# Sorting networks over a graph's neighbours: 36 gathered columns in 7 groups in place of 43 in 8

## The chip, the cores and the metric

The program runs on the 8 NeuronCores of one Trainium2 chip, one graph on each core, with no traffic between the cores. The metric is the device time in microseconds (us) of the slowest core. A core has TensorE (PE; its weight loads are PEld), VectorE (DVE), ScalarE (ACT), GpSimd (POOL) and SyncE (SP), which issues the DMAs here.

## What is computed

Each graph has 1024 nodes with 64 features. The features are layer-normalised and clipped at zero (h). Nodes with more than 10 neighbours lose some of them. Every node then takes, feature by feature, the quantiles 0.25, 0.5 and 0.75 of h over its neighbours and itself, weighed 0.25, 0.5, 0.25; h plus that goes through two dense layers and is added to x.

```python
h = jnp.maximum(_layernorm(x, axis=-1), 0.0)
adj_d = _dilate_adj(adj, mask)                       # thinned neighbour lists, with self
agg = _weighted_nanquantile_agg(h, adj_d > 0)        # sorted over neighbours, per feature
hid = jax.nn.relu(jnp.einsum('bnc,ch->bnh', h + agg, W1) + b1)
y = jnp.einsum('bnh,ho->bno', hid, W2) + b2
return x + y * mask[..., None]
```

## The kernel before, in words

**Tiles and classes.** The adjacency rows come in by eight DMAs of 512 KB. The nodes are then ordered by degree, so that 8 tiles of 128 places hold nodes of falling degree. CLASSES names, for tiles that are treated alike, (first tile, tiles, slots): class 0 is tile 0 with 14 neighbour slots, class 1 tile 1 with 7, class 2 tiles 2 and 3 with 5, class 3 tile 4 with 4, class 4 tiles 5 and 6 with 3, class 5 tile 7 with 2. A place that has fewer neighbours than its tile has slots leaves the upper slots empty (zero features, which sort as absent).

**Gathering.** A column is one slot of one tile: for its 128 places the 64 features of the neighbour in that slot. A row of 128 neighbour keys is spread over all partitions (the key row), VectorE compares it with the node numbers of each of the 8 node tiles (next_gather_hot, L862; ScalarE does five of them for group 1), and TensorE multiplies these one-hot matrices with h split in three bf16 parts (gather, L1562): 8 x 3 = 24 matmuls of 128x64 a column. All columns of a group share one PSUM bank and one one-hot instruction per node tile. ScalarE copies the group out of PSUM into the arena that the sorting works on (take_gathered, L1349 with a scale that zeroes removed neighbours, L1353 without). GROUPS lists (class, first slot, last slot).

**Key rows.** Groups 0, 1, 6 and 7 get theirs by matmuls (broadcast_row) and a ScalarE copy (rows, L1284). Groups 2 to 5 get them by DMA from turned_rows in DRAM (L567, class_rows). The rows of groups 6 and 7 need the final lists (kept_keys), and are made between the node tiles of gather(2). place_row, needed for putting results back in node order, is one more such DMA (L571); SP issues it once the first of these late rows has been copied.

**Order of the work.** Every engine runs its own list in program order, written out by hand; engines meet only at semaphores. TensorE: gather(0), move_own, gather(1) ... gather(5) with sum_class(3) and sum_class(4) between, then gather(6) with hidden_layer(0) and last_layer(0) inside it, gather(7), sum_class(2), sum_class(1), unplace_batch(0) and so on, until sum_top (L1603 to L1612) and the last unplacing. VectorE: the one-hots of a group, then a sort (sort_layer, L1018 maxima and L1026 minima), in turn; class 0 (TOP) is sorted last, then weigh_top. sort_layer(k) waits at its first layer for `evacuated` of every group that holds columns of class k (groups_of). ScalarE: take_gathered, unplace_tiles (two passes of 1024 columns a tile, L1387 and L1391), weight_matrices (L1361), sums_of, hidden_of (L1397) and take_part in a hand-written row. GpSimd weighs and sums classes 3 and 4 (L709 to L722) after their sorts, and is what sum_class(3) and sum_class(4) wait for. HOT_BUFFERS is 4: the one-hots of group g wait for gather(g - 4), and gather(g) waits until group g - 3 has been copied out of its bank.

A flag is raised, and a general path taken, if a node has more neighbours than the slots hold.

## Time and profile before

| | us |
|---|---|
| median of 3 runs | 104.5 |
| lowest, highest | 103.78, 105.7 |
| the profiled execution | 102.72 |
| span of its slowest core (core 2) | 101.0 |
| spans of the 8 cores | 98.1, 98.8, 101.0, 100.9, 98.4, 99.0, 99.8, 99.9 |
| busy on core 2: PE, DVE, ACT, POOL | 84.2, 77.3, 64.0, 21.4 |

A span is the time from a core's first to its last instruction; the profiled execution's own time is 1.72 us above the longest span. Busy time of TensorE holds pipelined matmuls, so its rows overlap: where a row's start is subtracted from the next row's start, that is the time that the work took. In the timeline each row is start, length, engine, line, operation, operands, count, and in brackets idle time just before it with what ended it.

### The profile page before, as it was taken

To read this page: it belongs to the slowest core of one execution; us is meant where nothing else is said; L and a number is where in the kernel's file an instruction comes from. 1 tells how busy PE (TensorE), PEld (TensorE's weight loads), DVE (VectorE), ACT (ScalarE), POOL (GpSimd) and SP (SyncE) were. 2 spreads that over 40 slices of the span, in tenths; PEclk is the share of its full clock that TensorE was granted. 3 is DMA by queue.
4 is the path that set the end of the run, shared out by engine and by line. 5 is a ranking of instruction groups with operands and counts; after the bars stand their busy time and mean duration, and the time that the engine had idled before them with its cause. 6 is when DMAs were issued, how large, how long until landed. Compare 5 with 4: busy or idle time off the path is not lost.

```text
span 101.0 us, 4153 instructions; the slowest of 8 cores (98.1 to 101.0 us)
## 1 busy us (share of the span) xinstructions
PE 84.2 (83%) x1740; PEld 70.3 (70%) x1740; DVE 77.3 (77%) x296; ACT 64.0 (63%) x150; POOL 21.4 (21%) x76
## 2 busy tenths in 40 slices
PE   0191897588999999999999999929999999999900
PEld 0170354254568999999999988728999987788900
DVE  1594089899989989999599999999955999930320
ACT  5026788609448999829739999983818693684000
POOL 7995694530000000000631920000000000000000
PEclk9999679999999999999999999996799999999996
DMA  2999999200000520006450000000000000000030
GB/s 41 219 248 292 318 315 361 79 0 3 6 0 14 109 69 6 0 6 71 95 97 0 6 0 6 6 0 0 0 6 0 6 0 0 0 10 0 6 106 17
DMA packets 2931, 6.37 MB, mean 63 GB/s; under 512 B 796, under 2 KB 1372, under 8 KB 2908
## 3 DMA queue, kind: packets, MB, share of 16 engines
q1 hardware_dynamic: 2908, 6.05, 23.0%
q8 instruction: 16, 0.26, 1.0%
q14 instruction: 7, 0.06, 0.2%
HBM read 5.51 MB, written 0.54 MB: 60 GB/s over the span
## 4 chain that ended last, share of the span: by engine, by line
PE 43%; ACT 19%; DMA 18%; DVE 10%; SPq 4%; issue 1%; DVEq 0%; ACTq 0%
DMA adj_in_sb<-in_adj 13%; PE ps L1562 9%; PE ps L1673 5%; DMA place_row<-turned_rows 5%; PE ps L1593 4%; ACT signs L1391 4%; SPq L555 4%; ACT arena L1349 4%; PE ps L1487 4%; PE ps L1641 3%; PE ps L1522 3%; ACT diag L1361 3%; DVE adj_in_sb L862 2%; PE ps L1501 2%; ACT off_place L1387 2%; ACT off_row L1387 2%
## 5 line engine op out<-in xcount | busy, mean ns | idle before, releaser
L1562 PE MATMUL ps<-h_parts,adj_in_sb 128*128 128x64 bf16 x576 | 19.4, 197 | 0.0
L1562 PEld LDWEIGHTS ps<-h_parts,adj_in_sb 128*128 128x128 f16 x576 | 18.8, 101 | 0.6 <-DVE adj_in_sb L862 0.5
L1018 DVE TENSOR_TENSOR arena<-arena 128x256 f32<-128x256 f32 (+5 forms) x45 | 14.2, 337 | 3.0 <-ACT arena L1353 2.2
L1562 PE MATMUL ps<-h_parts,gather_hot 128*128 128x64 bf16 x456 | 14.0, 193 | 0.0
L1562 PEld LDWEIGHTS ps<-h_parts,gather_hot 128*128 128x128 f16 x456 | 13.6, 98 | 0.2 <-issue 0.2
L1256 ACT ACTIVATE signs<-adj_in_sb,below 128x1024 f16<-128x1024 f32 x8 | 9.2, 1148 | 7.1 <-DMA adj_in_sb<-in_adj 7.0
L1026 DVE TENSOR_TENSOR arena<-arena 128x256 f32<-128x256 f32 (+5 forms) x42 | 13.6, 340 | 0.0
L1472 PE MATMUL ps<-eyes,ones_h 128*128 128x256 f16 x53 | 9.2, 328 | 4.6 <-POOL key_rows L621 4.6
L1472 PEld LDWEIGHTS ps<-eyes,ones_h 128*128 128x128 f16 x53 | 5.9, 120 | 7.1 <-POOL key_rows L621 4.6
L709 POOL TENSOR_TENSOR weighed<-arena,wgt 128x64 f32<-128x64 f32 (+1 forms) x8 | 2.6, 361 | 31.3 <-DVE wgt L996 27.5
L1361 ACT ACTIVATE diag<-ident,wgt 128x128 f32<-128x128 f32 x27 | 8.3, 395 | 0.0
L862 DVE TENSOR_SCALAR gather_hot<-class_rows,node_key 128x896 f16<-128x896 f16 (+1 forms) x16 | 6.1, 450 | 1.2 <-DMA class_rows<-turned_rows 1.2
L1375 ACT ACTIVATE y_parts<-ps 128x192 bf16<-128x192 f32 (+1 forms) x9 | 2.6, 294 | 6.1 <-PE ps L1641 3.7
L1349 ACT ACTIVATE arena<-ps,kept 128x64 f32<-128x64 f32 x29 | 6.4, 318 | 0.0
L862 DVE TENSOR_SCALAR adj_in_sb<-key_row,node_key 128x896 f16<-128x896 f16 x16 | 6.1, 456 | 0.0
L1522 PE MATMUL ps<-h_parts,onehot 128*128 128x64 bf16 x192 | 5.9, 193 | 0.0
L1522 PEld LDWEIGHTS ps<-h_parts,onehot 128*128 128x128 f16 x192 | 5.7, 98 | 0.1
L1673 PE MATMUL ps<-y_parts,signs 128*128 128x64 bf16 x168 | 5.7, 193 | 0.0
L1387 ACT ACTIVATE off_place<-place_row,place_key 128x1024 f16<-128x1024 f16 x4 | 4.6, 1150 | 1.8 <-DMA place_row<-turned_rows 1.8
L1673 PEld LDWEIGHTS ps<-y_parts,signs 128*128 128x128 f16 x168 | 5.3, 98 | 0.5 <-issue 0.3
L1462 PE MATMUL ps<-key_rows,ones_h 2*128 2x512 f16 x4 | 1.5, 384 | 4.2 <-ACT signs L1256 4.2
L1593 PE MATMUL ps<-diag,arena 128*64 128x128 f32 x40 | 5.0, 273 | 0.0
(214 smaller groups left out, 161.8 us busy)
## 6 DMA issues: line engine op xcount, KB each, us to landing
adj_in_sb<-in_adj SPq DMA_DIRECT2D x8, 512.0 KB, 10.1
class_rows<-turned_rows SPq DMA_DIRECT2D x1, 416.0 KB, 5.2
x_sb<-in_x SPq DMA_DIRECT2D x1, 256.0 KB, 2.9
...
class_rows<-turned_rows SPq DMA_DIRECT2D x1, 64.0 KB, 5.3
```

The source lines that it names most:

```text
L862: note(nc.vector.tensor_scalar(like_keys(g, hot_buffers[g % HOT_BUFFERS][:, t, 0:n * P]), keys_of(g), node_key[:, t:t + 1], None, ALU.is_e ...
L1018: firsts.append(larger and note(nc.vector.tensor_tensor(exchange_at(k, m, c, larger), exchange_at(k, m, c, first), exchange_at(k, m, c, se ...
L1026: last = note(nc.vector.tensor_tensor(exchange_at(k, m, c, smaller), exchange_at(k, m, c, first), exchange_at(k, m, c, second), ALU.min), ...
L1256: act.activation(signs[:, t, :], adj_in_sb[:, t, :], ACT.Sign, bias=below[:, 0:1], accum_out=acc[:, t:t + 1]).then_inc(signed, 1)
L1349: last = act.activation(wires(k)[:, s, t, :], gathered_ps[bank_of[g]][:, j, :], ACT.Copy, scale=kept[:, r0 + t, s:s + 1])
L1361: last = act.activation(diag[:, diag_no(k, t, r), :], ident[:, :], ACT.Copy, scale=wgt[:, r0 + t, r:r + 1])
L1387: act.activation(off_row[i][:, :], place_row[:, :], ACT.Abs, bias=place_key[:, r:r + 1], scale=-1.0).then_inc(off_row_ready, 1)
L1472: nc.tensor.matmul(busy_ps[bank], ones_h[:, :], eyes[:, 0:2, :], start=True, stop=True)
L1522: last = nc.tensor.matmul(own_ps[stage][:, r, :], onehot[:, t, r * P:(r + 1) * P], h_parts[:, t, part, :], start=(t, part) == (0, 0), stop ...
L1562: last = nc.tensor.matmul(gathered_ps[bank_of[g]][:, j, :], hot[:, t, j * P:(j + 1) * P], h_parts[:, t, part, :], start=(t, j, part) == (0 ...
L1593: last = nc.tensor.matmul(into, G[:, where[i], t, :], diag[:, diag_no(k, t, i), :], start=False, stop=i == ranks - 1, skip_group_check=True)
L1673: last = nc.tensor.matmul(out_ps[half][:, t, :], unplace[:, r, node * P:(node + 1) * P], y_parts[:, r, part, :], start=(n, t, r, part) == ...
```

## The change

Slots that only few places of a tile fill are no longer gathered as whole columns. What used to be 43 columns in 8 groups becomes 36 in 7. In one of them, PACKED (group 3, 4 columns), each column is cut into blocks of places: BLOCKS lists (column, first place, places, class, tile, slot), so that column 0 holds slot 7 of class 0 for its first 96 places and slot 9 for 32 places, and so on; column 3 also holds slots 10 to 13 of class 0 for 8 places each. PACKED's key row is made from the final lists by 12 narrow broadcasts, late_row(0). ScalarE copies the seven blocks to their slots without a scale, and the four smallest to the tile `small`, from where four DMAs of 8 partitions take them to the arena, since they end on other partitions than they start. GpSimd zeroes the blocked slots at the start. The capacity flag now compares with what each place can hold.

With that the order changes: late rows are made in gather(1) and gather(3); group 2's rows (5 in place of 13) and those of groups 4 and 5 come by DMA, the latter after own_moved 1 in place of gathered_sum 2; place_row follows the first late row, which is now earlier in ScalarE's list; unplace_tiles(0) is split; hidden_layer(0) and last_layer(0) stand in the last group, 6.

```diff
-    GROUPS = [(3, 0, 4), (4, 0, 3), (2, 0, 3), (2, 3, 5), (1, 0, 7), (5, 0, 2), (0, 0, 7), (0, 7, 14)]
-    EARLY = 6
+    PACKED = 3
+    GROUPS = [[(3, 0, s) for s in range(4)],
+              [(4, 0, s) for s in range(3)] + [(4, 1, s) for s in range(2)],
+              [(2, 0, s) for s in range(5)],
+              [None] * 4,
+              [(2, 1, s) for s in range(4)] + [(5, 0, 0)],
+              [(1, 0, s) for s in range(6)],
+              [(0, 0, s) for s in range(7)]]
...
+    BLOCKS = [(0, 0, 96, 0, 0, 7), (0, 96, 32, 0, 0, 9), (1, 0, 64, 0, 0, 8), (1, 64, 64, 2, 1, 4),
+              (2, 0, 64, 4, 1, 2), (2, 64, 64, 5, 0, 1), (3, 0, 64, 1, 0, 6)]
+    SMALL_COLUMN, SMALL_AT, SMALL_ROWS, SMALL_SLOTS = 3, 64, 8, [10, 11, 12, 13]
+    UNUSED = (3, 96, 32)
...
+    PLACED_ROWS = {2: [(16, 5)], 4: [(24, 4), (56, 1)], 5: [(8, 6)]}
+    EARLY_KEYS = [0, 1]
+    MASKED = [0, 1, 2, 4, 5]
...
-    groups_of = {k: [g for g, (j, s0, s1) in enumerate(GROUPS) if j == k] for k in range(NK)}
+    groups_of = {k: [g for g, group in enumerate(GROUPS)
+                     if any(c and c[0] == k for c in group) or g == PACKED and any(b[3] == k for b in BLOCKS)]
+                 for k in range(NK)}
...
-            for k, r in ROW_TILES.items():
-                if k == 1:
-                    sp.wait_ge(gathered_sum, 2)
-                n = (CLASSES[k][1] - 1) * SHORT + CLASSES[k][2]
-                sp.dma_start(class_rows[k][:, 0:n, :].rearrange("p r m -> p (r m)"),
-                             turned_rows[r * SHORT:r * SHORT + n, :].rearrange("r m -> (r m)").partition_broadcast(P)
-                             ).then_inc(rows_in[k], 16)
+            for g, pieces in PLACED_ROWS.items():
+                if g == 4:
+                    sp.wait_ge(own_moved, 1)
+                at = 0
+                for r, n in pieces:
+                    sp.dma_start(placed_rows[g][:, at:at + n, :].rearrange("p r m -> p (r m)"),
+                                 turned_rows[r:r + n, :].rearrange("r m -> (r m)").partition_broadcast(P)
+                                 ).then_inc(rows_in[g], 16)
+                    at += n
...
+            sp.wait_ge(small_out, 1)
+            for i, slot in enumerate(SMALL_SLOTS):
+                sp.dma_start(wires(TOP)[0:SMALL_ROWS, slot, 0, :],
+                             small[i * SMALL_ROWS:(i + 1) * SMALL_ROWS, :]).then_inc(small_in, 16)
...
+            blocked = sorted({(k, t, s) for _, _, _, k, t, s in BLOCKS if k != TOP})
+            pool.memset(wires(TOP)[:, 7:CLASSES[TOP][2], :, :], 0.0).then_inc(arena_clear, 1)
+            for k, t, s in blocked:
+                pool.memset(wires(k)[:, s, t, :], 0.0).then_inc(arena_clear, 1)
...
-                note(nc.vector.tensor_copy(flags[:, 2, 0:1], L4[:, CLASSES[TOP][2]:CLASSES[TOP][2] + 1]))
+                note(nc.vector.tensor_tensor(all_flags[:, 3 * T:3 * T + LIST], L4, over_slots[:, :], ALU.mult))
...
-                dve.wait_ge(*last)
-                note(nc.vector.tensor_copy(kept_keys[:, 0, :], lists[:, 0, :]), late_keys_ready)
+                dve.wait_ge(*listed[0])
+                note(nc.vector.tensor_copy(kept_keys[:, :, :], lists[:, :, :]), late_keys_ready)
...
+                    if k == TOP:
+                        dve.wait_ge(small_in, 16 * len(SMALL_SLOTS))
...
             gather_hot_through(2)
-            sort_together([(3, 0)], {0: [quantile_places], 1: [rank_distances]})
+            quantile_places()
+            rank_distances()
             gather_hot_through(3)
+            sort_together([(3, 0)])
             rank_weights()
             gather_hot_through(4)
             sort_together([(4, 0)])
             gather_hot_through(5)
             read_flags()
-            gather_hot_through(7)
+            gather_hot_through(6)
             sort_together([(2, 0)])
...
+                gathered = gathered_ps[bank_of[g]]
+                if g == PACKED:
+                    act.wait_ge(arena_clear, 1 + len([b for b in BLOCKS if b[3] != TOP]))
+                    a = SMALL_AT
+                    act.activation(small[:, :], gathered[a:a + 32, SMALL_COLUMN, :], ACT.Copy).then_inc(small_out, 1)
+                    for j, a, rows_, k, t, slot in sorted(BLOCKS, key=lambda b: b[3] == TOP):
+                        last = act.activation(wires(k)[0:rows_, slot, t, :], gathered[a:a + rows_, j, :], ACT.Copy)
...
             take_gathered(0)
+            rows(LATE, LATE + 1)
             take_own(1)
+            take_gathered(1)
             act.wait_ge(dist_ready, 1)
             act.activation(dist[:, :, :, :], dist[:, :, :, :], ACT.Abs).then_inc(tent_step, 1)
             act.wait_ge(tent_step, 1)
             for q in range(3):
                 last = act.activation(tent[:, :, q, :], dist[:, :, q, :], ACT.Relu, bias=share3[:, q:q + 1], scale=-1.0)
             last.then_inc(tents_ready, 1)
-            take_gathered(1)
-            rows(LATE, LATE + 2)
-            rows(LATE + 2, len(ROW_BANKS))
             take_gathered(2)
-            unplace_tiles(0)
+            rows(LATE + 1, len(ROW_BANKS))
+            unplace_tiles(0, 1)
             take_gathered(3)
+            unplace_tiles(1, 1)
+            take_gathered(4)
             act.wait_ge(weights_ready, 1)
             weight_matrices(2)
-            take_gathered(4)
             take_gathered(5)
             act.wait_ge(weights_in, 64)
             sums_of(0)
             unplace_tiles(2)
             hidden_of(0)
             take_part(0, 0)
-            take_gathered(6)
             weight_matrices(1)
             take_part(0, 1)
             take_part(0, 2)
-            take_gathered(7)
+            take_gathered(6)
...
+                if what == PACKED:
+                    for column, first, places, k, t, slot in BLOCKS:
+                        broadcast(kept_keys, CLASSES[k][0] + t, slot, column, first, places)
+                    for j, slot in enumerate(SMALL_SLOTS):
+                        broadcast(kept_keys, 0, slot, SMALL_COLUMN, SMALL_AT + j * SMALL_ROWS, SMALL_ROWS)
+                    broadcast(kept_keys, 0, SMALL_SLOTS[-1], *UNUSED).then_inc(rows_ready, 1)
+                    return
...
-            gather(1)
 
             def late_row(i):
                 if i == 0:
                     pe.wait_ge(late_keys_ready, 1)
                 broadcast_row(LATE + i)
 
-            gather(2, {1 + 2 * i: lambda i=i: late_row(i) for i in range(len(ROW_BANKS) - LATE)})
-            gather(3)
+            gather(1, {5: lambda: late_row(0)})
+            gather(2)
+            gather(3, {1: lambda: late_row(1), 4: lambda: late_row(2)})
             gather(4)
             sum_class(3)
             gather(5)
...
             nc.tensor.matmul(flag_ps, flag_row[:, 1:2], flag_row[:, 0:1], start=True, stop=True).then_inc(flag_sum, 1)
             pe.wait_ge(weights_in, 64)
             pe.wait_ge(rows_out, len(ROW_BANKS))
-            gather(6, {4: lambda: hidden_layer(0), 7: lambda: last_layer(0)})
-            gather(7, {1: lambda: subtract_part(0, 0), 5: lambda: subtract_part(0, 1)})
+            gather(6, {1: lambda: hidden_layer(0), 4: lambda: last_layer(0), 7: lambda: subtract_part(0, 0)})
+            subtract_part(0, 1)
```

On VectorE, at the sort of class 4 (the first row with evacuated1), before:

```order
L996 TENSOR_REDUCE wgt<-tent 128x96 [waits tents_ready]
L862 TENSOR_SCALAR gather_hot<-class_rows,node_key 128x896 [waits gathered_sum,rows_in1]
L862 TENSOR_SCALAR gather_hot<-class_rows,node_key 128x896 x7
L1018 TENSOR_TENSOR arena<-arena 128x256 [waits evacuated1,own_wired]
L1026 TENSOR_TENSOR arena<-arena 128x256
L1018 TENSOR_TENSOR arena<-arena 128x256 [waits dve_step]
L1026 TENSOR_TENSOR arena<-arena 128x256
L1018 TENSOR_TENSOR arena<-arena 128x128 [waits dve_step]
L1026 TENSOR_TENSOR arena<-arena 128x128
L862 TENSOR_SCALAR gather_hot<-class_rows,node_key 128x256 [waits gathered_sum,rows_in5]
L862 TENSOR_SCALAR gather_hot<-class_rows,node_key 128x256 x7
```

and now:

```order
L1020 TENSOR_REDUCE wgt<-tent 128x96 [waits tents_ready]
L885 TENSOR_SCALAR gather_hot<-placed_rows,node_key 128x640 [waits gathered_sum,rows_in4]
L885 TENSOR_SCALAR gather_hot<-placed_rows,node_key 128x640 x7
L1044 TENSOR_TENSOR arena<-arena 128x256 [waits evacuated3,evacuated1,own_wired]
L1052 TENSOR_TENSOR arena<-arena 128x256
L1044 TENSOR_TENSOR arena<-arena 128x256 [waits dve_step]
L1052 TENSOR_TENSOR arena<-arena 128x256
L1044 TENSOR_TENSOR arena<-arena 128x128 [waits dve_step]
L1052 TENSOR_TENSOR arena<-arena 128x128
L885 TENSOR_SCALAR gather_hot<-placed_rows,node_key 128x768 [waits gathered_sum,rows_in5]
L885 TENSOR_SCALAR gather_hot<-placed_rows,node_key 128x768 x7
```

The sort of class 4 now also waits for evacuated3, the copy of PACKED out of PSUM, and the one-hots of group 5 (six columns where there were two) stand behind it.

On ScalarE, from the copy of group 2 to that of group 4 (arena<-ps is a copy out of PSUM, signs and off_place belong to unplace_tiles), before:

```order
L1349 ACTIVATE arena<-ps,kept 128x64 [waits gathered_sum]
L1349 ACTIVATE arena<-ps,kept 128x64 x5
L1387 ACTIVATE off_place<-place_row,place_key 128x1024 [waits places_in,top_moved]
L1387 ACTIVATE off_row<-place_row,place_key 128x1024
L1391 ACTIVATE signs<-off_place,ones_f 128x1024 [waits off_row_ready]
L1391 ACTIVATE signs<-off_row,ones_f 128x1024 [waits off_row_ready]
L1349 ACTIVATE arena<-ps,kept 128x64 [waits gathered_sum]
L1349 ACTIVATE arena<-ps,kept 128x64 x3
L1361 ACTIVATE diag<-ident,wgt 128x128 [waits weights_ready]
L1361 ACTIVATE diag<-ident,wgt 128x128 x9
```

and now:

```order
L1318 ACTIVATE key_row<-ps 128x384 [waits rows_ready]
L1426 ACTIVATE off_place<-place_row,place_key 128x1024 [waits places_in,top_moved]
L1430 ACTIVATE signs<-off_place,ones_f 128x1024 [waits off_row_ready]
L1381 ACTIVATE small<-ps 32x64 [waits arena_clear,gathered_sum]
L1383 ACTIVATE arena<-ps 64x64 x4
L1383 ACTIVATE arena<-ps 96x64
L1383 ACTIVATE arena<-ps 32x64
L1383 ACTIVATE arena<-ps 64x64
L1426 ACTIVATE off_place<-place_row,place_key 128x1024 [waits scalar_unplace_ready]
L1430 ACTIVATE signs<-off_place,ones_f 128x1024 [waits off_row_ready]
```

The eight copies of group 3 (rows L1381 and L1383) stand behind one tile of unplacing and in front of the other, and that first tile waits for place_row (places_in).

On TensorE, from gather(4) to last_layer(0), before:

```order
L1562 MATMUL ps<-h_parts,gather_hot 128x64 x168
L1585 MATMUL ps<-ident,rest 64x128
L1562 MATMUL ps<-h_parts,gather_hot 128x64 x48
L1585 MATMUL ps<-ident,rest 64x128 x2
L1745 MATMUL ps<-flag_row 1x1
L1562 MATMUL ps<-h_parts,adj_in_sb 128x64 x105
L1622 MATMUL ps<-layers_sb,w1s 128x384
L1562 MATMUL ps<-h_parts,adj_in_sb 128x64 x63
L1639 MATMUL ps<-b_parts,ones_h 128x64
```

and now:

```order
L1611 MATMUL ps<-h_parts,gather_hot 128x64 x120
L1634 MATMUL ps<-ident,rest 64x128
L1611 MATMUL ps<-h_parts,gather_hot 128x64 x144
L1634 MATMUL ps<-ident,rest 64x128 x2
L1794 MATMUL ps<-flag_row 1x1
L1611 MATMUL ps<-h_parts,adj_in_sb 128x64 x42
L1671 MATMUL ps<-layers_sb,w1s 128x384
L1611 MATMUL ps<-h_parts,adj_in_sb 128x64 x63
L1688 MATMUL ps<-b_parts,ones_h 128x64
```

last_layer(0) (L1639, now L1688) has 369 gathering matmuls ahead of it in this stretch where it had 384, and behind it 63 in place of 168 (not in the piece).

## Rows read from the trace of the kernel before

**Rows 1.** The spans and mean granted TensorE clocks of two cores.

```profile
core 2: 101.0 us, clock 0.958
core 6: 99.8 us, clock 0.997
```

**Rows 2.** Timeline of TensorE on core 2, from gather(1) to sum_top.

```profile
39.93 4.36 PE L1562 MATMUL ps<-h_parts,gather_hot 128*128 128x64 bf16 x144
...
49.37 2.96 PE L1562 MATMUL ps<-h_parts,adj_in_sb 128*128 128x64 bf16 x96
52.17 5.06 PE L1562 MATMUL ps<-h_parts,gather_hot 128*128 128x64 bf16 x168
...
63.31 0.91 PE L1622 MATMUL ps<-layers_sb,w1s 64*128 64x384 f32 x2 [0.33 <-ACT layers_sb L1368]
...
67.93 0.20 PE L1639 MATMUL ps<-b_parts,ones_h 3*128 3x64 bf16 x1 [1.77 <-ACT layers_sb L1397]
...
75.98 0.43 PE L1588 MATMUL ps<-ident,h_own 128*64 128x128 f32 x2
...
89.63 0.43 PE L1603 MATMUL ps<-ident,h_own 128*64 128x128 f32 x2
...
91.42 0.60 PE L1612 MATMUL ps<-ident,top_part 128*64 128x128 f32 x4
```

**Rows 3.** Timeline of ScalarE on core 2, from take_own(0) to hidden_of(0).

```profile
40.08 0.20 ACT L1315 ACTIVATE h_own<-ps 128x64 f32<-128x64 f32 x1
40.18 0.20 ACT L1316 ACTIVATE arena<-ps 128x64 f32<-128x64 f32 x1
...
47.25 1.71 ACT L1284 ACTIVATE key_row<-ps 128x512 f16<-128x512 f32 x3
...
53.09 1.15 ACT L1387 ACTIVATE off_place<-place_row,place_key 128x1024 f16<-128x1024 f16 x1 [1.79 <-DMA place_row<-turned_rows]
...
57.26 0.90 ACT L1349 ACTIVATE arena<-ps,kept 128x64 f32<-128x64 f32 x4
58.05 3.03 ACT L1361 ACTIVATE diag<-ident,wgt 128x128 f32<-128x128 f32 x10
...
67.27 0.60 ACT L1397 ACTIVATE layers_sb<-ps,b1s 128x384 f32<-128x384 f32 x1
```

**Rows 4.** Timeline of VectorE on core 2, from the one-hots of group 2 on.

```profile
40.73 2.72 DVE L862 TENSOR_SCALAR adj_in_sb<-class_rows,node_key 128x768 f16<-128x768 f16 x8
...
45.99 2.19 DVE L862 TENSOR_SCALAR adj_in_sb<-class_rows,node_key 128x512 f16<-128x512 f16 x8
...
53.04 0.41 DVE L1018 TENSOR_TENSOR arena<-arena 128x256 f32<-128x256 f32 x1
...
55.03 2.76 DVE L862 TENSOR_SCALAR gather_hot<-class_rows,node_key 128x256 f16<-128x256 f16 x8
...
58.41 5.72 DVE L862 TENSOR_SCALAR adj_in_sb<-key_row,node_key 128x896 f16<-128x896 f16 x15
...
76.76 0.62 DVE L1018 TENSOR_TENSOR arena<-arena 128x448 f32<-128x448 f32 x1 [2.16 <-ACT arena L1353]
...
88.58 0.68 DVE L1052 SCALAR_TENSOR_TENSOR top_part<-arena,wgt,top_part 128x64 f32<-128x64 f32 x3
```

**Rows 5.** Timeline of GpSimd on core 2, the weighing of class 4.

```profile
55.24 1.60 POOL L709 TENSOR_TENSOR weighed<-arena,wgt 128x128 f32<-128x128 f32 x4 [3.82 <-DVE arena L1026]
```

**Rows 6.** Timeline of SP's queue on core 2, the issue of place_row.

```profile
47.89 0.32 SPq L571 DMA_DIRECT2D place_row<-turned_rows  x1
```

**Rows 7.** Timeline of TensorE on core 6, the same places as on core 2.

```profile
41.04 1.13 PE L1562 MATMUL ps<-h_parts,gather_hot 128*128 128x64 bf16 x33
...
68.12 0.20 PE L1639 MATMUL ps<-b_parts,ones_h 3*128 3x64 bf16 x1 [1.25 <-ACT layers_sb L1397]
...
74.68 0.43 PE L1588 MATMUL ps<-ident,h_own 128*64 128x128 f32 x2
```

**Rows 8.** TensorE on core 2 by windows: length, busy (count), granted clock, DMA, GB/s.

```profile
70.00:71.00 1.00, 1.00 (x24) 0.50 0.00 0
```

121 lines of the change are left out of this document (60 added, 61 removed).

## The prediction, made before the changed kernel was run

> **What bounds the kernel now.** I read first the spans and clocks of all cores, then TensorE's timeline, and last what ScalarE, VectorE and GpSimd do beside it. From gather(1) to sum_top TensorE has almost no gap on core 2: the reader should see that it waits only twice, 0.33 and 1.77 us, both times for ScalarE, in front of hidden_layer(0) and last_layer(0) [rows 2]. So the stage is TensorE's work with ScalarE as a near second. A gathering matmul takes 2.80 / 96 = 29.2 ns (49.37 to 52.17) [rows 2]; a column is 24 of them, 0.70 us. VectorE waits 2.16 us before it sorts class 0, and is done at 88.58 + 0.68 = 89.26, 2.16 us before TensorE's last pair of sum_top at 91.42 asks for it [rows 2, 4]. The cores differ: core 2 lost time to a halved clock, and ends at 101.0; core 6 starts gather(1) 1.11 us later and ends at 99.8 [rows 1, 2, 7].
>
> **What goes.** Seven columns are 168 matmuls, 4.90 us of a busy TensorE. On VectorE one group of eight one-hot instructions goes and others get narrower. That is the gross gain; what stays of it depends on whom TensorE now waits for. I walk through the new order in core 2's times, from gather(1) at 39.93 [rows 2], which ends move_own and does not move.
>
> **TensorE up to gather(4).** gather(1) has 120 matmuls, 3.50. The packed row is 12 narrow broadcasts. The 14 old ones cost 1.04 together (39.93 to 49.37 is 9.44, of which 288 gathering matmuls are 8.40), 0.074 each [rows 2]; by columns the 12 would be 0.3, by count 0.9; I take 0.5, between the two, as narrow gathering matmuls take less than these. gather(1) ends at 43.93, gather(2) at 47.43, gather(3) (96 matmuls and 7 broadcasts) at 50.75, gather(4) at 54.25, sum_class(3) at 54.65.
>
> **ScalarE and place_row.** The packed row leaves TensorE at 43.05, its copy takes some 0.55 (three such copies took 1.71) [rows 3], so SP can issue place_row at 43.6 where it did at 47.89 [rows 6]; it took 53.09 - 47.89 = 5.2 to reach ScalarE [rows 3, 6], so lands near 48.8. ScalarE's last late row comes at 49.7 and is copied at 50.2: it no longer waits 1.79 for place_row. One tile of unplacing is two of the four passes in 57.26 - 53.09 = 4.17, so 2.1, to 52.3. Then the eight copies of PACKED. A plain copy of 64 features takes 0.10 (40.08 to 40.18), one with a scale 0.20 (57.26 to 58.05 for four) [rows 3]; the new ones have no scale, so 0.8, with 1.6 as the other bound. evacuated3 is at 53.1.
>
> **The new wait.** VectorE's sort of class 4 used to start at 53.04 after the one-hots of group 4 [rows 4]. Those one-hots now end near 51.3 (five columns, 0.30 to 0.36 each, between the 0.27 of four and 0.34 of six) [rows 4], but the sort waits for evacuated3 until 53.1. Behind it stand the one-hots of group 5, which gather(5) needs. The sort took 1.99 (53.04 to 55.03), the first one-hot 0.4: gather(5) starts at 55.5, and TensorE waits 0.85. It ends at 59.7. sum_class(4) and the flag matmul bring 60.55. GpSimd starts on class 4 at 55.3 (0.2 after the sort, as at 55.24) and has been done by then [rows 4, 5].
>
> **hidden_layer(0) and last_layer(0).** ScalarE goes on from 53.1: second tile 2.1, five scaled copies 1.0, ten weight matrices 2.9, to 59.1 [rows 3]; it waits for gather(5) until 59.7, six copies 1.2, sums 0.4, two tiles 4.2, hidden_of 0.45: 65.95. TensorE has its first two node tiles of gather(6) done at 61.8 and hidden_layer(0) with 63 matmuls (2.85, from 63.31 to 67.93 - 1.77) [rows 2] at 64.65, so waits 1.3. Behind last_layer(0) only 63 matmuls are left. On core 6, whose clock stayed up, 68.12 to 74.68 is 6.56 with 168 of them [rows 7]; now 6.56 - 105 x 0.0292 = 3.5, and subtract_part(0, 1) waits 0.75 more, since seven weight matrices (2.05) stand between ScalarE's first two parts [rows 3]. sum_class(2) starts at 70.05, where it stood at 75.98: 5.9 earlier on core 2 [rows 2]. All cores get the same distance, 30.1 from gather(1); core 6 goes from 74.68 to 71.15, 3.5 earlier [rows 7].
>
> **VectorE behind it.** 55.03 to 76.76 less 2.16 is 19.57 of work [rows 4]. One eight of 7-column one-hots goes (3.05; fifteen took 5.72), the eight of group 5 grow from 2.7 to 3.2 [rows 4]: 17.05, so class 0's sort starts at 72.15, 4.6 earlier. It is done at 84.65, and TensorE wants it at 91.42 - 5.93 = 85.5: still hidden, by 0.85 where it was 2.16. From sum_class(2) to the end nothing changes. The round trip of `small` has from 52.5 to 72.15; the longest like it, place_row, took 5.2. GpSimd's clearing lies in its early idle time, the longer CAST and the wider flags add 0.1 on VectorE, in cover.
>
> **Sum.** Core 2 goes to 101.0 - 5.9 = 95.1, core 6 to 99.8 - 3.5 = 96.3 and sets the end [rows 1]. With the 1.72 around the span that is 98.0 against 102.72, a factor 0.954. The median of the three runs was 104.5, 1.7% above the profiled execution; the factor on it gives **99.7**.
>
> **A rule that speaks against it.** Eight one-hots of two columns took 2.68, 0.34 each, while GpSimd worked, and four columns 0.27 with GpSimd still [rows 4, 5]: something of GpSimd's slows them. The Trainium skill, SBUF — State Buffer, section "SBUF: two separate sides", says that VectorE's two-port operations and GpSimd take one port pair in turns, each for its whole instruction. By the rows the six-column one-hots take 0.4, by that rule up to one GpSimd instruction more each, which is the first rival below. The trace agrees that they disturb each other, and does not show by how much for six columns.
>
> **Rivals.**
> - GpSimd in the way. Each of group 5's one-hots waits for a GpSimd instruction of 1.60 / 4 = 0.4 [rows 5]: 3.2 more on VectorE, of which 0.85 is hidden, and gather(5) at 0.8 a tile instead of 0.53 stretches by 2.2. For it: the 0.34 above. Against it: 0.34 is under 0.6. It gives 96.3 + 2.3 = 98.6, so 102.1.
> - The clock halves again. On core 2 the granted clock was 0.50, the 1.2 GHz level, in 70 to 71, after TensorE had stood 1.77 [rows 2, 8], and last_layer(0) to sum_class(2) took 8.05 against 6.56 on core 6, which had stood 1.25 [rows 2, 7]. My wait of 1.3 is between, nearer to core 6's. It costs 1.5: 101.2.
> - No such waits. If ScalarE is quicker than I have it, TensorE gains until VectorE's sort of class 0 sets the end, 0.85 away: 98.8.
> - place_row lands no earlier than before, near 53.1. Then unplacing, evacuated3 and gather(5) are all 2.9 later, TensorE stands long enough for the clock to fall, and 96.3 + 2.9 + 1.5 = 100.7 makes 104.2, no change. From 53.4 on it is slower than before, microsecond for microsecond; at 55.5 it would be 106.7. Against it: the queue ahead of it moves less (group 2's 5 rows for 13) and at an earlier hour.
> - The change doesn't do what it says: a place with more neighbours than its blocks hold raises the flag, and the general path runs, far beyond any of these times. Nothing in the trace tells the counts of each place.
>
> **Numbers.** Forecast 0.47 (its own range 99.0 to 100.5), clock 0.22, GpSimd 0.08, no waits 0.12, place_row late 0.08 (0.02 of it slower), flag 0.01, and 0.02 for something slower that I don't see. Low end 98.0, 0.8 under the no-wait case; high end 102.6, above the clock and GpSimd cases, with 0.11 beyond it and some 0.05 below the low end. A measurement of this kernel can tell about 2% from no change, which is 102.4. Faster 0.86 (forecast, clock, no waits and most of GpSimd), within 2% 0.10, slower 0.04.
>
> **What would show it.** 864 gathering matmuls where there were 1032; place_row issued about 4 us earlier; VectorE waiting about 1.8 for ScalarE's L1383 before class 4's sort; TensorE waiting near 0.85 at gather(5)'s first matmul and 1.3 at last_layer(0); class 0's sort starting without a wait; sum_top never waiting for VectorE. The prediction is wrong if evacuated3 comes much after 53, if the clock is 0.50 after last_layer(0), or if sum_top waits.

## The result, and the profile after

| | before | changed |
|---|---|---|
| median | 103.52 us (20 runs) | 105.64 us (20 runs) |
| lowest, highest | 101.26, 106.09 | 103.78, 107.67 |
| ratio to before, 95% interval | | 1.0227 [1.0147, 1.0308] |
| the profiled execution | 102.72 | 106.87 |

The change makes the kernel slower by some 2%; the prediction was 99.7, with 0.86 on faster. Ratios, here and below, are formed from fast executions alone, while the profiled one (as those of e1, e4 and e18) was a slow one, with core 4 the most disturbed, so beside core 4's numbers stand those of the other cores. The spans and clocks of the changed kernel's cores, where [rows 1] had 101.0 and 99.8:

```profile
core 1: 99.9 us, clock 0.977
...
core 3: 98.8 us, clock 0.980
core 4: 105.1 us, clock 0.915
...
core 6: 101.5 us, clock 0.944
```

TensorE's timeline on core 4, the slowest, which answers to [rows 2, 7]:

```profile
41.64 2.79 PE L1611 MATMUL ps<-h_parts,gather_hot 128*128 128x64 bf16 x90
...
44.61 1.01 PE L1611 MATMUL ps<-h_parts,gather_hot 128*128 128x64 bf16 x29
48.39 0.20 PE L1611 MATMUL ps<-h_parts,gather_hot 128*128 128x64 bf16 x1 [2.78 <-issue]
48.43 5.91 PE L1611 MATMUL ps<-h_parts,adj_in_sb 128*128 128x64 bf16 x144
54.18 0.39 PE L1581 MATMUL ps<-ident_h,kept_keys 128*128 128x128 f16 x4
...
62.82 5.91 PE L1611 MATMUL ps<-h_parts,gather_hot 128*128 128x64 bf16 x144 [2.13 <-DVE gather_hot L885]
68.66 0.65 PE L1634 MATMUL ps<-ident,rest 128*64 128x128 f32 x4
...
75.13 0.20 PE L1688 MATMUL ps<-b_parts,ones_h 3*128 3x64 bf16 x1 [1.58 <-ACT layers_sb L1436]
...
76.52 3.19 PE L1611 MATMUL ps<-h_parts,adj_in_sb 128*128 128x64 bf16 x63
79.52 0.35 PE L1699 MATMUL ps<-y_parts,minus_ident 128*128 128x64 bf16 x3
80.29 0.28 PE L1699 MATMUL ps<-y_parts,minus_ident 128*128 128x64 bf16 x3 [0.42 <-ACT y_parts L1414]
80.50 0.43 PE L1637 MATMUL ps<-ident,h_own 128*64 128x128 f32 x2
```

Four waits stand here. The first, 2.78 us in front of the last matmul of gather(1), has no engine to its name: "issue" says that TensorE waited for nothing that the profile shows. The others were forecast, at other sizes. Behind three of the waits the matmuls run at half speed for part of the way: 144 take 5.75 us (48.43 to 54.18) and 5.84 (62.82 to 68.66) where 144 at 29.2 ns [rows 2] take 4.2, and 63 take 3.00 where they take 1.84. From gather(1) to sum_class(2) it is 38.86 us, and 33.80 to 38.11 on the other seven cores; before it was 32.93 to 36.05 (33.64 on core 6 [rows 7]), and 30.1 was forecast.

The same core by windows (length, busy and count of PE, PEld, DVE, ACT, POOL, then the granted clock, DMA share, GB/s), around the first wait:

```profile
46.00:48.00 2.00, 0.00 (x0) 0.00 (x0) 2.00 (x9) 0.43 (x4) 0.00 (x0) 1.00 0.53 72
...
50.00:52.00 2.00, 2.00 (x42) 2.00 (x40) 1.09 (x5) 1.00 (x4) 0.28 (x2) 0.50 0.15 33
```

The granted clock is 0.50 (the 1.2 GHz level) after TensorE had stood, as in [rows 8].

Core 3 has the shortest span, and its clock fell only behind last_layer(0). Yet from gather(1) to sum_class(2) it took 34.01 us, where the six cores of the kernel before that kept their clock there took 32.93 to 34.05:

```profile
44.97 0.20 PE L1611 MATMUL ps<-h_parts,gather_hot 128*128 128x64 bf16 x1 [0.77 <-issue]
...
58.15 4.39 PE L1611 MATMUL ps<-h_parts,gather_hot 128*128 128x64 bf16 x144 [2.14 <-DVE gather_hot L885]
...
68.94 0.20 PE L1688 MATMUL ps<-b_parts,ones_h 3*128 3x64 bf16 x1 [1.59 <-ACT layers_sb L1436]
...
70.33 3.06 PE L1611 MATMUL ps<-h_parts,adj_in_sb 128*128 128x64 bf16 x63
...
73.97 0.34 PE L1699 MATMUL ps<-y_parts,minus_ident 128*128 128x64 bf16 x3 [0.42 <-ACT y_parts L1414]
```

These four waits sum to 4.92 us, and the seven columns that went were worth 4.90: the columns went, and waits of their size stand in their place. Not all of the 4.92 is new, as the kernel before stood 0.55 to 1.78 us at last_layer(0); but core 3's 63 matmuls took 2.87 us (70.33 to 73.20) in place of 1.84 as well.

VectorE and ScalarE on core 4, where the forecast wait for the packed group is (answers to [rows 3 to 5]):

```profile
60.26 0.43 DVE L1044 TENSOR_TENSOR arena<-arena 128x256 f32<-128x256 f32 x1 [5.74 <-ACT arena L1383]
...
62.26 4.20 DVE L885 TENSOR_SCALAR gather_hot<-placed_rows,node_key 128x768 f16<-128x768 f16 x8
```

```profile
55.82 0.49 ACT L1318 ACTIVATE key_row<-ps 128x384 f16<-128x384 f32 x1 [0.52 <-PE ps L1581]
56.21 1.14 ACT L1426 ACTIVATE off_place<-place_row,place_key 128x1024 f16<-128x1024 f16 x1
57.38 1.15 ACT L1430 ACTIVATE signs<-off_place,ones_f 128x1024 f16<-128x1024 f16 x1
58.55 0.22 ACT L1381 ACTIVATE small<-ps 32x64 f32<-32x64 f32 x1
58.67 1.46 ACT L1383 ACTIVATE arena<-ps 64x64 f32<-64x64 f32 x7
60.03 1.14 ACT L1426 ACTIVATE off_place<-place_row,place_key 128x1024 f16<-128x1024 f16 x1
```

ScalarE does the two passes of the tile of unplacing (2.34 us), then the eight copies (58.55 to 60.03, 1.48 us), and only then VectorE may sort class 4, behind which the one-hots of group 5 stand. On the eight cores VectorE waits 3.42 to 5.75 us here, where 1.8 was forecast.

### The profile page after: what moved, and what is told of

Its sections match the earlier page's. It is cut to its first block, busy times and chain, and to the rows that moved or that the text cites. A ratio compares the mean times of both kernels' runs of the same rounds, so it can differ in the third digit from the quotient of the medians.

```text
span 105.1 us, 3841 instructions; the slowest of 8 cores (98.8 to 105.1 us)
## 1 busy us (share of the span) xinstructions
PE 83.4 (79%) x1576; PEld 69.0 (66%) x1576; DVE 77.3 (73%) x300; ACT 63.2 (60%) x152; POOL 22.1 (21%) x81
## 4 chain that ended last, share of the span: by engine, by line
PE 61%; DMA 13%; ACT 10%; issue 5%; SPq 4%; DVE 3%; DVEq 0%; ACTq 0%
PE ps L1611 21%; DMA adj_in_sb<-in_adj 13%; PE ps L1561 5%; PE ps L1722 5%; PE ps L1642 4%; PE ps L1526 4%; SPq L567 3%; PE ps L1690 3%; PE ps L1511 3%; ACT off_place L1426 2%; ACT signs L1430 2%; PE ps L1540 2%; PE ps L1503 2%; PE ps L1671 2%; PE ps L1656 1%
## 5 line engine op out<-in xcount | busy, mean ns | idle before, releaser
L1611 PE MATMUL ps<-h_parts,gather_hot 128*128 128x64 bf16 x480 | 16.5, 200 | 4.9 <-issue 2.8
L1611 PEld LDWEIGHTS ps<-h_parts,gather_hot 128*128 128x128 f16 x480 | 15.9, 103 | 5.2 <-issue 5.2
L1611 PE MATMUL ps<-h_parts,adj_in_sb 128*128 128x64 bf16 x384 | 14.9, 207 | 0.0
L1611 PEld LDWEIGHTS ps<-h_parts,adj_in_sb 128*128 128x128 f16 x384 | 14.4, 108 | 0.6 <-issue 0.5
L732 POOL TENSOR_TENSOR weighed<-arena,wgt 128x64 f32<-128x64 f32 (+1 forms) x8 | 3.2, 426 | 39.5 <-DVE wgt L1020 31.4
L1387 ACT ACTIVATE arena<-ps,kept 128x64 f32<-128x64 f32 x25 | 5.6, 317 | 7.8 <-PE ps L1611 7.3
L885 DVE TENSOR_SCALAR gather_hot<-placed_rows,node_key 128x640 f16<-128x640 f16 (+1 forms) x16 | 7.3, 523 | 0.0
L1430 ACT ACTIVATE signs<-off_place,ones_f 128x1024 f16<-128x1024 f16 x5 | 5.8, 1151 | 0.1
L1426 ACT ACTIVATE off_place<-place_row,place_key 128x1024 f16<-128x1024 f16 x5 | 5.7, 1143 | 0.0
L790 DVE MAX8 word_int<-ps 128x8 int32<-128x256 f32 x8 | 3.0, 421 | 3.0 <-PE ps L1503 3.0
```

The source lines that it names most:

```text
L885: note(nc.vector.tensor_scalar(hot_buffers[g % HOT_BUFFERS][:, t, 0:n * P], keys_of(g), node_key[:, t:t + 1], None, ALU.is_equal), gather_ ...
L1387: last = act.activation(wires(k)[:, slot, t, :], gathered[:, j, :], ACT.Copy, scale=kept[:, r, slot:slot + 1])
L1426: act.activation(off_row[i][:, :], place_row[:, :], ACT.Abs, bias=place_key[:, r:r + 1], scale=-1.0).then_inc(off_row_ready, 1)
L1430: act.activation(unplace[:, UNPLACE_BY_SCALAR[first + i], :], off_row[i][:, :], ACT.Relu, bias=ones_f[:, 0:1], scale=-1.0).then_inc(scalar ...
L1611: last = nc.tensor.matmul(gathered_ps[bank_of[g]][:, j, :], hot[:, t, j * P:(j + 1) * P], h_parts[:, t, part, :], start=(t, j, part) == (0 ...
```

## The wait without a name: experiments on the transfers

Instructions come through DMA queues of their own, and q8 fits TensorE's: 14 packets of 16 KB for 3152 matmuls and weight loads, which at 254 a packet are 12.4. On core 4 it moved nothing from 42 to 46, and one packet between 46 and 47 (rows: queue, packets, MB, share of the 16 engines); q1 is SP's data:

```profile
q1 hardware_dynamic: 265, 0.21, 15.3%
...
q1 hardware_dynamic: 49, 0.08, 48.5%
q8 instruction: 1, 0.02, 6.0%
```

Over the whole kernel it moves 0.23 MB. Between the first and the second issue wait of cores 1, 2, 5, 6 and 7 lie 127 matmuls with their weight loads, 254 instructions. The packet came between 42.50 and 42.75 on cores 1 and 3, between 44.50 and 44.75 on core 7 and between 46.00 and 46.25 on core 4, and TensorE went on at 45.01 and 44.97, 47.01 and 48.39. On all eight cores it went on 2.1 to 2.5 us after its packet. The Trainium skill, Runtime: NRT & Kernel Launch, section "Instruction fetch mechanics", says that instructions come in blocks of 16 KiB, 256 instructions, over a DMA queue of the sequencer's own while the block before runs, and that the cost is mostly hidden. The sizes agree with the trace; that it is hidden does not hold here.

In flight on core 4 in those microseconds are the moved transfers of the rows of groups 4 and 5 (352 KB, issued by 39.9), and from 45.42 place_row. The first experiments move only the rows, and leave place_row at its hour. Ratios are to the kernel before, beside 1.0227 for the changed kernel.

**e1.** Rows behind place_row:

```diff
             for g, pieces in PLACED_ROWS.items():
                 if g == 4:
-                    sp.wait_ge(own_moved, 1)
+                    sp.wait_ge(rows_out, LATE + 1)
+                    sp.dma_start(place_row[:, :],
...
```

> Edit to the changed kernel: the three transfers of the rows of groups 4 and 5 are issued right behind place_row (near 45) and no longer near 39. The stall in question: on all eight cores TensorE stands 0.42 to 2.78 us in the last tile of gather(1), with no engine named (issue), and its instructions come through a DMA queue of their own, one packet of 20 KB about every 4 us; in the changed kernel the packet near 42 comes at 42.5 on cores 1 and 3, at 44.6 on core 7 and at 46.1 on core 4, and TensorE goes on 2.3 us after it on each. Theory A (the packet stands behind the moved transfers, which ran from 39 to 45): the issue wait in gather(1) falls under 0.3 us on every core; a wait for the rows of group 4 takes its place, 1 to 3 us in front of gather(4), so the time stays at 103.5 to 106. Theory B (the place is bad by the number of instructions ahead of it, whatever the transfers do): the issue wait stays, 0.4 to 2.8 us at the same matmul, and the time is 106 to 108.

(The packets are of 16 KB, not 20.) Measured: 1.0123 [1.0062, 1.0183], which overlaps the changed kernel's interval, so that no gain is shown. No issue wait in gather(1) or gather(2) on any core. Instead there is one in gather(4), 0.17 to 1.02 us on seven cores, while the rows are in flight. Core 7's TensorE, and its queues from 44 to 54 (42 to 46, 45 to 53, 53 to 54):

```profile
44.47 4.36 PE L1610 MATMUL ps<-h_parts,adj_in_sb 128*128 128x64 bf16 x144
...
54.53 1.20 PE L1610 MATMUL ps<-h_parts,gather_hot 128*128 128x64 bf16 x31 [3.20 <-DVE gather_hot L884]
56.32 3.83 PE L1610 MATMUL ps<-h_parts,gather_hot 128*128 128x64 bf16 x89 [0.59 <-issue]
```

```profile
q1 hardware_dynamic: 52, 0.10, 7.7%
q8 instruction: 1, 0.02, 1.6%
...
q1 hardware_dynamic: 364, 0.41, 19.2%
...
q1 hardware_dynamic: 256, 0.21, 62.0%
q8 instruction: 1, 0.02, 5.8%
```

The packet due in gather(2) came after 44.5, before any row was in flight; the next came just before 54, and TensorE went on at 56.32. The wait has moved with the transfers and not stayed with the number of instructions ahead of it: theory B falls, and the transfers are what delays the packet. That it stands behind them, as theory A has it, the traces do not bear out. Core 3 of the changed kernel, from 42.50 to 42.75 and from 43 to 44:

```profile
q8 instruction: 1, 0.02, 22.7%
q1 hardware_dynamic: 9, 0.01, 9.5%
...
q1 hardware_dynamic: 128, 0.16, 42.5%
```

A packet of instructions landed while 128 packets of data were still to come; in e1, on core 7, some 300 came in the half microsecond behind it.

**e2.** Rows without a wait:

```diff
-                if g == 4:
-                    sp.wait_ge(own_moved, 1)
```

> Edit to the changed kernel: the three transfers of the rows of groups 4 and 5 wait for nothing and are issued right behind those of group 2, near 33 to 35. Theory A (instruction packet behind transfers that are in flight when it is asked for): these transfers are done near 41, so the packet near 42 is in time on more cores, the issue wait in gather(1) falls to under 0.5 us on most of them and the time by 1 to 2 us to some 104; if the packet asked for near 38 is caught in its place, the stall turns up one packet earlier, in move_own, and nothing is gained. Theory B (a bad place by instruction count): the issue wait stays at 0.4 to 2.8 us in the last tile of gather(1), time 105.6.

Measured: 1.0341 [1.0201, 1.0482]. The issue wait stands on all eight cores after the third matmul of gather(1), 1.67 to 4.04 us, and that is 128 matmuls earlier than in the changed kernel: one packet earlier, where the theory had put it, if not yet in move_own. Core 6:

```profile
40.89 0.25 PE L1609 MATMUL ps<-h_parts,gather_hot 128*128 128x64 bf16 x3
45.18 4.23 PE L1609 MATMUL ps<-h_parts,gather_hot 128*128 128x64 bf16 x87 [4.04 <-issue]
```

**e8 and e9.** The same on the kernel before, whose rows waited for gathered_sum 2 (44.3); e8 waits for own_moved 1, e9 for own_moved 2:

```diff
                 if k == 1:
-                    sp.wait_ge(gathered_sum, 2)
+                    sp.wait_ge(own_moved, 1)
```

> Edit to the kernel before, not to the changed one: the transfers of class 1's and class 5's rows wait for TensorE's first move of own features (near 36 to 39) in place of the second group's sum (44.3). Nothing else differs: same columns, same groups, same late rows. Theory A: the issue wait that the changed kernel has turns up in the kernel before too, 0.4 to 2.8 us in gather(1) or gather(2) on most cores, and it gets 1 to 2% slower. Theory B (the wait belongs to the new groups or to the packed row): no issue wait over 0.3, ratio 0.995 to 1.005.

> Edit to the kernel before: the transfers of class 1's and class 5's rows wait for the end of move_own (near 40) in place of the second group's sum (44.3). One step earlier than that, near 36 to 38, they were in flight from 37 to 42, the packet of instructions came at 41 to 42, and TensorE had no issue wait. Theory A: it is a matter of the hour. In the kernel before a packet lands near 44 to 45, and now 288 KB are in flight from 41.5 to 46; the packet comes 1 to 2 us late where the slack is some 1.2 us (a packet lasts 3.8 us of matmuls and is of use 2.3 us after it lands), so an issue wait of 0.3 to 1.5 us turns up in gather(2) on most cores, ratio 1.003 to 1.015. Theory B (only the changed kernel's own instructions or pieces can stall): no issue wait over 0.3, ratio 0.995 to 1.005.

Measured: e8 1.0028 [0.9976, 1.0081], no issue wait; e9 a median of 104.04 beside 104.31 without an interval, issue waits on core 2 alone (0.28 and 1.59). Both went against theory A as I had put it: the hour alone does not do it. (The kernel before itself has issue waits of 0.18 and 0.24 us, on cores 4 and 7 in gather(4).) What is in flight differs too: e9 has 288 KB there, drained on core 0 from 42 to 45.5 between two packets of instructions; the changed kernel has 352 KB in half again as many DMA packets (384 for 256), drained from 39 to between 44 and 46.

**e13, e15, e17** ask what in the pieces does it: the one-row piece made two rows; class 5's rows in the kernel before (as e9) cut into one-row pieces; the long pieces made seven rows each, with the one-row piece and its column first.

```diff
-    PLACED_ROWS = {2: [(16, 5)], 4: [(24, 4), (56, 1)], 5: [(8, 6)]}
+    PLACED_ROWS = {2: [(16, 5)], 4: [(24, 4), (56, 2)], 5: [(8, 6)]}
```

```diff
+                for a, m in ([(0, 1), (1, 1)] if k == 5 else [(0, n)]):
```

```diff
-    PLACED_ROWS = {2: [(16, 5)], 4: [(24, 4), (56, 1)], 5: [(8, 6)]}
+    PLACED_ROWS = {2: [(16, 5)], 4: [(56, 1), (24, 7)], 5: [(8, 7)]}
```

> Edit to the changed kernel: the piece of one row of group 4 (256 bytes for each partition) becomes one of two rows (512 bytes), the second of which nobody reads; 32 KB more are moved. Theory C (it is the small pieces that make the rows drain for 6 us): from the first packet of group 4's rows to the last passes under 4 us in place of 6, the issue waits in gather(1) fall under 0.5 us on most cores, ratio 1.00 to 1.01. Rival D (the pieces' size is no matter, only hour and bytes): drain and issue waits as they are, 0.4 to 2.8 us, ratio 1.02.

> Edit to the kernel before: the rows' transfers at the end of move_own, as in the run that had issue waits on one core only, and besides class 5's two rows come as two pieces of one row (256 bytes for each partition) in place of one piece. Same bytes. Theory C: the rows, in flight from 41.5, drain 2 us longer, an issue wait of 0.3 to 1.5 us turns up in gather(1) or gather(2) on most cores, ratio 1.00 to 1.01. Rival D: no issue wait over 0.3 on most cores, ratio as before.

> Edit to the changed kernel: the pieces of group 4's and group 5's rows are seven rows long (1792 bytes for each partition, as the kernel before had), in place of four and six; the rows behind are read by nobody; the piece of one row stands first. 128 KB more are moved, in as many packets. Theory E (the length of a packet decides how fast the rows drain): they drain in 3 us, the issue waits in gather(1) fall under 0.5 us on most cores, ratio 1.005 to 1.015. Rival D (only the hour decides: what is in flight when the packet of instructions is asked for): issue waits of 0.4 to 2.8 us stay, ratio 1.02 to 1.03.

Measured: e13 1.0357 [1.0238, 1.0475], issue waits in gather(1) of 0.74 to 2.23 us on seven cores; theory C falls. e15 1.006 [0.9999, 1.0121], issue waits on two cores (0.57 and 2.14, 1.04) where e9 had one: unclear. e17 1.0471 [1.0266, 1.0677], 1.26 to 2.96 us on all eight cores: theory E falls. The shortest wait is longer than the changed kernel's 0.42 with 128 KB more in flight, but the two intervals overlap, so that it is worse is not shown. What is left is how much is still queued when a packet is asked for; that is argued from the runs together, and no run varied it alone.

**e12.** The rows paced, one transfer at a time:

```diff
                 if g == 4:
-                    sp.wait_ge(own_moved, 1)
+                    sp.wait_ge(own_moved, 2)
+                if g == 5:
+                    sp.wait_ge(rows_out, LATE + 1)
+                    sp.dma_start(place_row[:, :],
...
+                    sp.wait_ge(gathered_sum, 3)
```

> Edit to the changed kernel: the paced transfers alone (group 4's rows at the end of move_own, place_row at its old place, group 5's rows and the weights behind the third group's sum); ScalarE's order is as changed. Theory A: the issue waits fall under 1 us on all cores, 1 to 1.5 us gained on the slowest core, and since the clock no longer halves behind the long ones, ratio 1.005 to 1.01 where the changed kernel has 1.0227. Rival: what the issue waits cost is in the cover of the 3.5 to 5.7 us for which VectorE waits, the wait in front of gather(5) grows by as much, and the ratio stays at 1.02.

Measured: 1.01 [1.0015, 1.0186]. The issue wait left gather(1) and came in gather(2), 0.25 to 2.24 us on all eight cores. The interval overlaps the changed kernel's, so a gain is not shown, nor what the issue waits by themselves cost the kernel.

## Experiments on ScalarE's order

**e3.** The packed group ahead of unplacing, and **e4**, the hidden layer ahead of the fourth tile:

```diff
-            unplace_tiles(0, 1)
             take_gathered(3)
-            unplace_tiles(1, 1)
+            unplace_tiles(0)
```

```diff
-            unplace_tiles(2)
+            unplace_tiles(2, 1)
             hidden_of(0)
+            unplace_tiles(3, 1)
```

> Edit to the changed kernel: ScalarE takes the packed group ahead of the first tile of unplacing, and does the two tiles together behind it. Theory: the 3.5 to 5.7 us for which VectorE waits in front of class 4's sort are ScalarE's, and 2.1 of them are that tile. The wait gets 2.1 us shorter (about 1.4 to 3.6), TensorE's wait of 2.13 in front of gather(5) falls to under 0.3, the wait at last_layer(0) stays at 1.6, and the time falls by 2 us to some 103.5, by up to 3.5 where the clock had halved in gather(5). Rival: unplacing and the copies of group 4 come later by the same amount, gather(6) waits for its bank or the wait at last_layer(0) grows from 1.6 to 3.7, and the time stays at 105.6.

> Edit to the changed kernel: ScalarE unplaces one tile and not two ahead of the hidden layer of the first batch, and the second behind it. Theory: the wait of 1.6 at last_layer(0) is two ScalarE passes (2.1) too long; it is gone, and the 63 matmuls behind it take 1.9 us where they took 2.9 to 3.2 at half clock. That is 2.6 us for TensorE, of which VectorE, which is done with class 0 about 1.8 us before sum_top's last pair asks for it, lets 1.8 through: 103.8. Rival 1: the clock halves all the same, after subtract_part's wait, which grows from 0.4 to some 2 as the tile now stands in front of the first part: 105.0. Rival 2: nothing of it reaches the end, because VectorE sets it: 105.6.

Measured: e3 1.0019 [0.996, 1.0078]. On core 1 VectorE's wait is 1.21, where it was 3.42 (on all cores 1.21 to 4.05):

```profile
53.99 0.42 DVE L1044 TENSOR_TENSOR arena<-arena 128x256 f32<-128x256 f32 x1 [1.21 <-ACT arena L1383]
```

TensorE's wait in front of gather(5) fell from 2.13 to 0.45 on all cores, and gather(5) takes 4.4 us on each. 0.8 us came back: 0.60 at hidden_layer(0) and 1.77 in place of 1.59 at last_layer(0). The theory holds, with a small part of the rival. e4 0.9874 [0.9787, 0.996]: no wait at last_layer(0), and the 63 matmuls behind it take 2.0 us on all eight cores, where it was 2.89 to 3.43 in the changed kernel. subtract_part(0, 1) waits 0.93 in place of 0.42. Both intervals lie apart from the changed kernel's, so it is shown that the changed kernel loses time at both waits. The second is not of the change alone: the kernel before stood there too (0.55 to 1.78 us), and was not run with e4's edit, so what the seven columns bring apart from the better order stays open.

**e5** has both, **e16** besides the second part ahead of class 1's weight matrices:

```diff
-            weight_matrices(1)
             take_part(0, 1)
+            weight_matrices(1)
```

> Edit to the changed kernel: both orders of ScalarE together, the packed group ahead of unplacing and the hidden layer of the first batch ahead of the fourth tile. Alone they brought 2.1% (1.0227 to 1.0019) and 3.5% (1.0227 to 0.9874) against the kernel before. Theory: VectorE limits what the second brings (on core 1 TensorE waited 0.3 for class 0 in sum_top), and the first makes VectorE earlier by 1.7, so the two add up, 0.965 to 0.975. Rival: ScalarE's passes only move, the waits of the two places come back in front of hidden_layer(0) and of the parts, and together they bring no more than the better one: 0.985.

> Edit to the changed kernel: all three edits of ScalarE's order (packed group first, hidden layer first, second part first), transfers as changed. With the paced transfers the same three gave 0.9675. Theory A: the paced transfers brought little (issue waits of 0.3 to 1.9 us had only moved on to gather(2)), so without them the ratio is 0.965 to 0.975, with issue waits of 0.4 to 2.8 us in gather(1). Rival: the issue waits in gather(1) are longer and halve the clock on a core of most runs, ratio 0.98.

Measured: e5 0.9796 [0.9669, 0.9923], e16 0.9806 [0.9657, 0.9955]. Both are faster than the kernel before; that they beat e4 these intervals do not show. Their issue waits in gather(1) are still there, up to 2.6 and 2.78 us. **e14** is e16 with e13's piece of two rows:

> Edit to the changed kernel: the piece of two rows, and all three edits of ScalarE's order (packed group first, hidden layer first, second part first); the transfers at the hours of the changed kernel. Theory C: no issue wait over 0.5 us, spans of 94 to 96 on all cores, ratio 0.95 to 0.96. Rival D: as the same kernel with the one-row piece.

Measured: 0.9818 [0.9713, 0.9923], as e16, with issue waits of 0.77 to 2.79 us: theory C falls again.

**e10 and e11** pair e12's pacing with e5 and with e16; **e6** pairs e5 with group 4's rows at TensorE's first late row (rows_ready), then place_row, then group 5's rows; **e7** is e6 with VectorE's one-hots of group 5 ahead of class 4's sort.

```diff
             for g, pieces in PLACED_ROWS.items():
                 if g == 4:
-                    sp.wait_ge(own_moved, 1)
+                    sp.wait_ge(rows_ready, LATE + 1)
```

> Edit to the changed kernel: both orders of ScalarE, and the transfers of group 4's rows wait for TensorE's first late row (near 43.3), those of group 5's rows stand behind place_row. Theory A (TensorE's instruction packet stands behind rows in flight): nothing is in flight at 42, so the issue wait in gather(1) is gone on all cores, while with the rows ahead of place_row VectorE waits less than 1 us for group 4's rows; an issue wait of 0.2 to 1 us may turn up later, in gather(3) or gather(4), as it did with all rows behind place_row. The kernel gains 1 us over the one without this edit. Theory B (transfers are no matter, or any place of theirs costs the same): same time as the one without this edit, within 0.7 us.

> Edit to the changed kernel: as the kernel with both orders of ScalarE and the rows of group 4 at TensorE's first late row, and besides VectorE makes the one-hots of group 5 ahead of class 4's sort. Theory: the last wait of 0.45 in front of gather(5) goes and the wait for the packed group falls on no one, 0.4 us gained. Rival: the rows of group 5 land only near 52 to 53, VectorE waits for them with class 4's sort still behind, GpSimd gets class 4 some 3 us later and TensorE waits for it in sum_class(4): 1 to 2 us lost.

> Edit to the changed kernel: both orders of ScalarE, and the transfers one by one: group 4's rows (160 KB) at the end of move_own, place_row at its old place, group 5's rows (192 KB) and the weights behind the third group's sum (near 49). Theory A: each packet of instructions (asked for near 40.4, 44.2, 48.9, 52.5) finds at most one transfer ahead of it, so no issue wait is over 1 us on any core, most are under 0.3; against the kernel with both orders alone (0.9796) this gives 1.5% more, 0.965. Rival: group 4's rows (in flight 41.7 to 45) hold the packet of 44.2, issue waits of 1 to 2 us remain in gather(1) or gather(2), 0.975 to 0.98.

> Edit to the changed kernel: as the kernel with both orders of ScalarE and the paced transfers, and ScalarE takes the second part of the first batch's result ahead of the seven weight matrices of class 1. Theory: TensorE's wait of 1.1 in front of subtract_part(0, 1) falls under 0.4, and the kernel is 0.7 us faster than the one without this edit. Rival: VectorE, which is done with class 0 near the time when sum_top asks for it, sets the end, and TensorE waits there for the 0.7 us: same time.

Measured: e6 0.9697 [0.9606, 0.9789], e7 0.9744 [0.9391, 1.0096], e10 0.9846 [0.9747, 0.9945], e11 0.9675 [0.9535, 0.9815]. In e6 the issue wait left gather(1) and stands in gather(2) or gather(4) on six cores, 0.7 to 1.9 us. In e7 TensorE waits up to 2.0 us for GpSimd in sum_class(4), as the rival said; what that costs the interval does not tell. In e10 the wait stays in gather(2) on seven cores, up to 2.44: the rival again. On its core 0 group 4's rows alone, 160 KB, take from 42 to 48:

```profile
q1 hardware_dynamic: 256, 0.16, 13.1%
```

In e11 subtract_part(0, 1) waits 0.42 where e10 had 1.12.

**e18** is e6 with e16's third edit.

> Edit to the changed kernel: all three edits of ScalarE's order, group 4's rows at TensorE's first late row, place_row, then group 5's rows. With two of the three edits this was 0.9697; the third took 0.7 us off TensorE's wait in front of subtract_part(0, 1). Theory: 0.955 to 0.965, issue waits of 0.5 to 1.9 us in gather(2) or gather(4). Rival: VectorE sets the end and the third edit brings nothing, 0.97.

Measured: 0.9642 [0.9405, 0.9879], median 100.18 us beside 103.57: it beats the kernel before and the changed one; that it beats e5, e6, e11 or e16 the interval does not show. Core 6, with no wait at last_layer(0):

```profile
40.02 2.79 PE L1612 MATMUL ps<-h_parts,gather_hot 128*128 128x64 bf16 x90
...
52.79 2.77 PE L1612 MATMUL ps<-h_parts,gather_hot 128*128 128x64 bf16 x89 [1.17 <-issue]
...
68.88 0.26 PE L1700 MATMUL ps<-y_parts,minus_ident 128*128 128x64 bf16 x3 [0.42 <-ACT y_parts L1415]
69.07 0.43 PE L1638 MATMUL ps<-ident,h_own 128*64 128x128 f32 x2
```

From gather(1) to sum_class(2) it is 29.05 us (28.90 to 31.86 on the eight cores), where I had forecast 30.1 for the changed kernel. On cores 4 and 5 TensorE now waits 0.16 to 0.19 us for class 0 in sum_top, so there VectorE is the next bound.

## Why the prediction was wrong

The forecast put sum_class(2) 30.1 us behind gather(1); core 4 took 38.86. The difference of 8.8 us, step by step on core 4:

- **TensorE up to gather(4)** was the step that failed. I let it run without a stop from gather(1) on, since on core 2 it had. It stood 2.78 us in gather(1), and the 144 matmuls behind took 1.5 us more: 4.3 us. All that I weighed about the moved transfers was when their data lands; I never asked what else travels over the DMA engines. I held the earlier hour of the rows to be in favour of the change, and it was the trouble.
- **The new wait** in front of gather(5) was the right mechanism at the wrong size: 2.13 for 0.85, 1.3 more. The eight copies took 1.48 us where I took 0.8; my upper bound was 1.6. A tile of unplacing took 2.34 for 2.1, the first six-column one-hot 0.52 for 0.4, and the rest came from late rows, for which ScalarE waited 0.52. e3 shows the wait to be ScalarE's order.
- **hidden_layer(0) and last_layer(0):** 1.58 for 1.3, 0.3 more; subtract_part(0, 1) 0.42 for 0.75, 0.3 less.
- **The clock** was a rival at 0.22. I placed 1.3 nearer to core 6's 1.25 than to core 2's 1.77 [rows 2, 7]. At 1.58 the clock halved on all eight cores (2.89 to 3.43 us for 63 matmuls), 1.2 us on core 4, and at 2.13 in front of gather(5) on cores 4 and 0 too, 1.6 us on core 4. I had never priced it for more than one wait.

These make 8.4 of the 8.8. A small part is the sum itself: its terms 65.95, 3.5 and 0.75 make 70.2 and not 70.05, so that the distance should have been put at 30.3.

On the other cores the same steps failed at smaller sizes. The issue waits in gather(1) are 0.42 to 2.09 us there, the wait in front of gather(5) is 2.13 or 2.14 on each, and the clock is halved behind last_layer(0) on each. Core 3 is 3.9 us over the forecast: 0.8 for the issue wait, 1.3 for the wait in front of gather(5), 1.0 for the clock, 0.3 more at last_layer(0) and 0.3 less behind it, and the rest in smaller pieces. So without the long issue wait the kernel would still not have gained what I forecast.

Of the GpSimd rival the mechanism was there at a smaller size. The six-column one-hots of group 5 took 0.52 us each with GpSimd at work, where the rival had 0.8 and the forecast 0.4. In e7 GpSimd stood while the same eight ran, and they took 0.34 each (2.7 in all):

```profile
L886 DVE TENSOR_SCALAR gather_hot<-placed_rows,node_key 128x768 f16<-128x768 f16 x8 | 2.7, 410 | 0.0
```

gather(5) did not stretch by it: 4.3 us on the six cores whose clock stayed up.

Right were: the gross gain (864 gathering matmuls, 4.90 us), place_row some 3 to 4 us earlier (issued at 44.01 on core 3), the places of both waits, ScalarE's L1383 as their cause, and class 0's sort, which starts without a wait. The chances were wrong for a second reason: a wait can cost twice, by itself and by the half clock behind it, and in two rivals only had I let that happen, once in each. It does not follow every wait: six cores stood 2.13 us in front of gather(5) and kept the clock, and core 7 stood 2.09 us in gather(1), and its next 126 matmuls took the usual time.

What stays open: how the 16 KB packet is held up. It came late with data in flight, whether the packets ahead were short or long (e13, e17), and yet ahead of part of that data (core 3). The Trainium skill, DMA: Bandwidth & Descriptors, section "Queues, rings and completion order", says that each DMA engine takes its queues in turn, a packet of each, by which the instructions should wait for little; no run here shows it. Open too is why 160 KB took six us in e10 with the DMA engines 13% busy, where e9 moved 0.25 MB in three.
